# Stacked queries of the first layer by way of scratch memory: nine transfers a half in place of thirty on chip

**Profiler page.** One profiled execution on the slowest core, in us unless ns is written; L12 is line 12 of the kernel. 1 busy time (PEld: TensorE's weight loads), 2 busy tenths in 40 slices (PEclk: granted clock), 3 DMA queues, 4 the chain that ended last, 5 costly groups with the idle time before them and its releaser, 6 DMA issues.

```text
span 687.0 us, 10851 instructions
## 1 busy us (share of the span) xinstructions
PE 624.0 (91%) x3763; PEld 425.3 (62%) x3763; DVE 360.7 (52%) x658; ACT 294.3 (43%) x587; POOL 96.3 (14%) x79
## 2 busy tenths in 40 slices
PE   6999889998999988998999998998999998989795
PEld 4776665675556656675556665675557665664464
DVE  4656442756762545656752545556763445556403
ACT  2325426433455454443455454533454454523161
POOL 5331600050040020050040020050040010000000
PEclk9789999999999999999999989999999999999998
DMA  8936450025101340124101331015101340000002
GB/s 273 289 99 215 116 137 2 20 47 137 37 3 39 88 144 31 26 48 131 37 2 43 87 122 49 21 46 139 37 2 37 84 122 12 1 12 1 1 1 76
DMA packets 35279, 48.43 MB, mean 70 GB/s; under 512 B 13139, under 2 KB 17667, under 8 KB 35232
## 3 DMA queue, kind: packets, MB, share of 16 engines
q1 hardware_dynamic: 33024, 41.72, 22.0%
q0 software_dynamic: 1248, 4.72, 2.2%
q10 hardware_dynamic: 960, 1.31, 0.7%
HBM read 17.85 MB, written 9.60 MB: 40 GB/s over the span
## 4 chain that ended last, share of the span: by engine, by line
PE 70%; DVE 12%; ACT 6%; issue 6%; DMA 3%; SPq 1%; POOL 1%; ACTq 0%; DVEq 0%; POOLq 0%
PE bank L1210 50%; PE bank L1426 7%; PE bank L1143 3%; PE bank L1294 3%; DVE nmax L973 2%; DVE cmax L1077 2%; DVE nmax L1045 1%; DMA QS<-nmaxT 1%; ACT recH L751 1%; PE bank L1253 1%; PE bank L1341 1%; DMA X_sb<-in_xT 1%; PE bank L1158 1%; ACT PO L803 1%; PE bank L1354 1%
## 5 line engine op out<-in xcount | busy, mean ns | idle before, releaser
L1077 DVE TENSOR_REDUCE cmax<-bank 128x1 f32<-128x512 f32 x96 | 60.6, 680 | 18.8 <-PE bank L1210 18.7
L832 ACT ACTIVATE PO<-bank 128x384 f32<-128x384 f32 x128 | 54.0, 501 | 36.8 <-PE bank L1210 36.4
L743 ACT ACTIVATE loaded_P<-bank 128x512 f32<-128x512 f32 x80 | 43.1, 599 | 45.3 <-PE bank L1210 44.9
L658 POOL TENSOR_TENSOR XL<-X_sb,XH 128x1024 fp32r<-128x1024 f32 x8 | 19.3, 2415 | 261.0 <-ACT XH L708 261.0
L1426 PE MATMUL bank<-PO,X1N_sb 128*64 128x192 f32 x512 | 52.0, 335 | 0.0
L973 DVE TENSOR_REDUCE nmax<-bank 128x8 f32<-128x512 f32 x64 | 40.8, 681 | 20.2 <-PE bank L1210 20.1
L1210 PE MATMUL bank<-GS_sb,CAS_sb 127*128 127x512 f32 x96 | 38.4, 455 | 5.7 <-DVE cmax L1077 2.8
L1426 PEld LDWEIGHTS bank<-PO,X1N_sb 128*64 128x64 f32 x512 | 32.6, 136 | 14.3 <-issue 9.4
L1025 DVE SCALAR_TENSOR_TENSOR X_sb<-bank,bo_sb,X_sb 128x512 f32<-128x512 f32 x24 | 18.0, 749 | 41.6 <-PE bank L1210 41.5
L1210 PE MATMUL bank<-CAS_sb,GS_sb 128*128 128x384 f32 x128 | 36.5, 375 | 2.2 <-ACT PO L832 1.8
L1037 DVE TENSOR_TENSOR q1L<-bank,q1H 128x512 fp32r<-128x512 f32 x24 | 16.6, 691 | 39.8 <-ACT q1H L784 39.8
(11 more groups left out here) (178 smaller groups left out, 1313.5 us busy)
## 6 DMA issues: line engine op xcount, KB each, us to landing
QS<-q0H SPq DMA_DIRECT2D x156, 64.0 KB, 2.0
X_sb<-in_xT POOLq DMA_DIRECT2D x6, 768.0 KB, 6.4
QS<-q0L SPq DMA_DIRECT2D x64, 64.0 KB, 2.0
out_T<-x1T SPq DMA_DIRECT2D x8, 512.0 KB, 3.1
X_sb<-in_xT SPq DMA_DIRECT2D x2, 768.0 KB, 8.4
QS<-q0H ACTq DMA_DIRECT2D x20, 64.0 KB, 4.2
QS<-nmaxT SPq DMA_DIRECT2D x8, 160.0 KB
scratch_V<-early_V SPq DMA_DIRECT2D x1, 1280.0 KB, 7.4
```

Source lines behind the costliest of these rows:

```text
L658: nc.gpsimd.tensor_tensor(XL[:], X[:, 0:2, half(s)], XH[:, 0:2].bitcast(F32), ALU.subtract)\
L743: R0.read(nc.scalar.activation(P0[:, i], R0.bank("sT", s, i)[:], ACT.Exp, scale=SCALE0), "sT", s, i)
L832: R1.read(nc.scalar.activation(PCA[:, n % CSLOTS], R1.bank("csT", p, kt)[:, 0:PC], ACT.Exp, scale=SCALE1), "csT", p, kt)
L1077: R1.read(nc.vector.tensor_reduce(cmax2[:, m, s:s + 1], R1.bank("cmax", m, s)[:], axis=AX.X, op=ALU.max), "cmax", m, s)
```

**Old kernel.**

| | before |
|---|---|
| time, median of 3 | 689.76 us (687.44 to 690.03) |
| profiled execution, its own time | 688.71 us |
| its span | 687.0 us |
| TensorE matmul (PE) busy | 624.0 us (91%) |
| VectorE (DVE) busy | 360.7 us (52%) |
| ScalarE (ACT) busy | 294.3 us (43%) |
| stack transfers issued by SyncE (SPq) | 220 |
| stack transfers issued by ScalarE (ACTq) | 20 |
| data moved | 48.43 MB |

**Reference program.**

```python
q = (hidden_states @ Wq).reshape(B, Sq, HEADS, head_dim).transpose(0, 2, 1, 3)
k = (encoder_hidden_states @ Wk).reshape(B, Skv, HEADS, head_dim).transpose(0, 2, 1, 3)
v = (encoder_hidden_states @ Wv).reshape(B, Skv, HEADS, head_dim).transpose(0, 2, 1, 3)
scores = jnp.einsum('bhqd,bhkd->bhqk', q, k) / jnp.sqrt(jnp.asarray(head_dim, q.dtype))
probs = jax.nn.softmax(scores, axis=-1)
...
out = jnp.einsum('bhqk,bhkd->bhqd', probs, v)
out = out.transpose(0, 2, 1, 3).reshape(B, Sq, H)
out = out @ Wo + bo
return out + residual
```

**Change tried.** Each tile's two parts go to a new scratch tensor `Q0` in device memory (two parts of 320 rows and 512 columns), six transfers in a half. After the third tile SyncE waits for all six, and issues three transfers that each fill one of the three row segments of `QS0` for all ten pairs. The transfers that ScalarE issued in the start (`third_rows`) are gone, and TensorE waits on one semaphore.

```diff
-         ("project0", 0, 0, 0), ("project0", 0, 0, 1), ("project0", 0, 0, 2), *(("third_rows", 0, 0, t) for t in range(3)), ("values0_of", 0),
+         ("project0", 0, 0, 0), ("project0", 0, 0, 1), ("project0", 0, 0, 2), ("values0_of", 0),
...
-         ("project0", 0, 1, 2), ("third_rows", 0, 1, 0), ("handover", 0, 0), ("weights_ready",), ("project1", 0, 0, 0), ("maxima0", 0, 1, 0),
-         ("project1", 0, 0, 1), ("third_rows", 0, 1, 1), ("maxima0", 0, 1, 1), ("project1", 0, 0, 2), ("third_rows", 0, 1, 2), ("hold", 0, 5), ("maxima0", 0, 1, 2),
+         ("project0", 0, 1, 2), ("handover", 0, 0), ("weights_ready",), ("project1", 0, 0, 0), ("maxima0", 0, 1, 0),
+         ("project1", 0, 0, 1), ("maxima0", 0, 1, 1), ("project1", 0, 0, 2), ("hold", 0, 5), ("maxima0", 0, 1, 2),
...
             def project0(b, s, t):
                 R0.wait_read(sp, b, "q", s, t)
-                for j, p in enumerate(pairs_of(t)):
-                    r = slice(32 * j, 32 * j + 32)
-                    lo = q0L[r, t] if t < 2 else q0H[64 + 32 * j:96 + 32 * j, t]
-                    for seg, x in zip(SEG, (q0H[r, t], lo, q0H[r, t])):
-                        if isinstance(b, int) and seg is SEG[2]:
-                            continue
-                        sp.dma_start(QS0[seg, p].bitcast(F32), x.bitcast(F32)).then_inc(stack_here, 16)
+                rows = slice(P * t, P * t + FT[t])
+                lo = q0L[:, t] if t < 2 else q0H[FT[2]:P, t]
+                for part, x in enumerate((q0H[0:FT[t], t], lo)):
+                    sp.dma_start(scr["Q0"][part, rows], x.bitcast(F32)).then_inc(stack_out, 16)
+                if t < 2:
+                    return
+                sp.wait_ge(stack_out, (b * 2 + s) * 96 + 96)
+                for seg, part in zip(SEG, (0, 1, 0)):
+                    sp.dma_start(QS0[seg].bitcast(F32), scr["Q0"][part].rearrange("(p r) c -> r p c", p=PAIRS0))\
+                        .then_inc(stack_here, 16)
...
-            def third_rows(b, s, t):
-                act.wait_ge(q0_hi, (b * 2 + s) * 3 + (t + 1))
-                for j, p in enumerate(pairs_of(t)):
-                    act.dma_start(QS0[SEG[2], p].bitcast(F32), q0H[32 * j:32 * j + 32, t].bitcast(F32))\
-                        .then_inc(third_here, 16)
...
-                    if isinstance(b, int):
-                        pe.wait_ge(stack_here, (s + 1) * 2 * PAIRS0 * 16)
-                        pe.wait_ge(third_here, (s + 1) * PAIRS0 * 16)
-                    else:
-                        pe.wait_ge(stack_here, (u * 3 * PAIRS0 + PAIRS0) * 16)
+                    pe.wait_ge(stack_here, u * 48 + 48)
...
+    scr["Q0"] = nc.dram_tensor("scratch_Q0", [2, F, HALF], F32, kind="Internal").ap()
```

More of the change, by code:

```diff
@@ L385, in layers @@
         STORES = 16 * (2 + 4 + B)
-        keys_stored, stack_here, third_here = sem("keys_stored"), sem("stack_here"), sem("third_here")
+        keys_stored, stack_out, stack_here = sem("keys_stored"), sem("stack_out"), sem("stack_here")
         shift_here = [sem(f"shift_here{i}") for i in range(3)]
@@ L857, in _ @@
             run(act, {"split_query": split_query, "split_weights": split_weights, "tables": tables, "tokens_split": tokens_split,
-                      "context_done": context_done, "handover": handover, "split0": split0, "split1": split1, "project0": project0, "third_rows": third_rows, "shift0": shift0,
+                      "context_done": context_done, "handover": handover, "split0": split0, "split1": split1, "project0": project0, "shift0": shift0,
                       "attend0": attend0, "rec_split0": rec_split0, "rec_split1": rec_split1,
```

**Forecast.** TensorE, busy 91% of the span with an in-order queue, was taken to set the pace. Minus 2.2 us for ScalarE's issues plus 1.5 for three turns gave about 689.0 us, range 685.0 to 694.0.

**Outcome.** The kernel now needs 0.6% more time.

| | before | after |
|---|---|---|
| time, median of 8 | 688.72 us (683.79 to 690.03) | 692.31 us (690.83 to 694.41) |
| profiled execution, its own time | 688.71 us | 690.83 us |
| its span | 687.0 us | 689.1 us |
| its mean granted TensorE clock | 0.970 | 0.958 |
| TensorE matmul busy | 624.0 us | 628.1 us |

The change made the kernel slower: ratio after to before 1.006, 95% interval 1.0033 to 1.0088. Ratios here come from executions made in rounds, so they are not exactly the quotients of the medians.

A forecast was written before the change was run, and what follows sets the result against it.

The forecast's parts named there:

- no change: Whole kernel: time of about 689.0 us, within 0.5% of before, chance 0.50; faster and slower 0.25 each.
- The step that failed: Start's first half: stack needed at 44.21, some 19 us after its last subtraction, behind loads in flight; loss 0 to 1 us.
- ScalarE's issues in the start's second half: Start's second half: without ScalarE's transfer issues about 2 us go, perhaps 3 with two later pauses; minus 2.2 in the sum.
- SyncE's saved issues in the turns: Turns: SyncE's 18 us of issue per half shrinks, but it held nobody up, so nothing is gained.
- The turns' second halves: Each of three turns, second half: stack there between 237 and 241 us, needed at 239.83; 0 to 1.5 us lost, 0.5 taken.
- The strongest rival: Start and every second half: half-rate loads into 32 partitions, waits of 3 to 4 us, about 698 us; chance of slower 0.25.

**Why it came out slower.**

The prediction was 689.0 us and no change; the time was 692.31 us, 0.6% above before. That lies in the range, on the other side of the bound for "no change".

**The main cause is the stack of the start's first half.** By way of memory it arrives after TensorE is ready for it. With that one half put back on chip, and the other seven left on the new path, the kernel took 684.50 us against 688.92 of before, ratio 0.9953 (0.9918 to 0.9989), where the whole change gave 1.006 (1.0033 to 1.0088) and, measured again, 1.0022 (0.9987 to 1.0057). With the turns put back on chip instead, and the start left on the new path, the loss stayed: 1.0029 (1.0005 to 1.0053). Between 1.0022 and 0.9953 lie 0.7%, about 4.7 us; the two come from different comparisons whose intervals just touch, so this size is rough.

The traces show the mechanism. Four profiles have the whole stack of that half from memory: two of the change itself, one with matmuls added ahead of the turns, and one with the turns on chip. TensorE is ready for the stack at 43.5 to 45.3 us. In the first profile of the change the stores are issued from 24.4 to 28.1 us. The loads may only go out when all stores have landed, at 34.0 to 36.6 us in the four, and the last load lands 10.5 to 11.8 us after its issue, at 45.4 to 48.2 us. The scores were late by 0.25 and 3.5 us in the two profiles of the change, by 2.5 us with the added matmuls and by 3.6 us with the turns on chip. Behind this longest wait the granted clock was 0.50 for 8.5 us, where it is 1.00 with the stack on chip, and the time from the matmuls ahead of the scores to the first cast of layer two's input grew from 32.99 to 40.66 us. So a delay of 3.6 us cost 7.7. The Trainium skill, "TensorE: Matmul & The Clock Gate", section "HAM oscillation — how this bites in real kernels", describes this: in its kernel, which waits for a transfer between bursts of matmuls, each next burst starts at the lower rate. The trace agrees for the longest wait, with 16 matmuls where 33 fit at full clock; behind the wait of 0.25 us the clock stayed at 1.00.

**The step that failed** is the prediction's "the start's first half needs its stack at 44.21, some 19 us after its last subtraction, behind loads still in flight: 0 to 1 us". The place was named, but the sum took 0 for it: minus 2.2 for ScalarE and plus 1.5 for three turns are all that it holds. It measured 0.7 and 5.9 us in the two profiles of the change, and 7.7 us with the turns on chip. Two things were left out of it. The path was not added up with the landing times of that stretch: a landing of 2.0 us, the median of the small transfers, was used for the turn's stores, while among the start's loads, with the DMA engines fully busy at 258 to 283 GB/s, it was about 6 us from the last store's issue until the loads could go out. The kernel before had shown this: its small transfers landed after 5.1 us in the median there. Then 3.7 us of issue, 6 of stores and 11.4 from the first load's issue to the last landing make 21 us, from 24.4 to 45.4, where TensorE had begun at 44.21 before. And a wait was priced as itself, without the clock that falls behind it. That traffic of several queues meets on the same engines is also in the Trainium skill, "Trainium Kernel Development and Optimization", section "Key Constraints"; the trace agrees with the 6.3 to 6.5 us of the 256 KB stores there against their 2.0 to 2.3 us in the median of the whole kernel.

**ScalarE's issues in the start's second half: right.** The prediction took 2 to 3 us for them. TensorE's wait of 1.77 us at the maxima is gone; the stretch that held it is 2.16 us shorter at equal clock, and the next one 1.48 us shorter because its clock is 1.00 and not 0.84. With ScalarE freed and the stack kept on chip the kernel took 0.9969 of before (0.9933 to 1.0005), about 2 us less, with an interval that just holds 1.

**SyncE's saved issues in the turns: right.** They were taken at nothing, and from the last subtraction to the scores a turn's second half takes 16.15 us after and 16.14 or 16.15 before.

**The turns' second halves: the mechanism was right, the loss too large.** The prediction had the loads going out some 3.2 us after the last subtraction and the stack there 12.6 to 16.6 us after it, at a loss of 0 to 1.5 us in each of three turns. In the first turn the loads went out 3.4 us after the subtraction and the last landed 11.4 us later, 14.8 us after it and 0.6 us ahead of the scores; the intervals of matmuls there are those of before. The strongest rival, loads at half rate into 32 partitions with waits of 3 to 4 us in the start and in every second half, had the size of the start's longer waits right, but not their reason, and not the turns: the loads landed some 3 us apart, where the prediction had taken 3.7. A turn's loss measured 0 where 0.5 each were taken. That the kernel with the start's first half on chip is faster than before, with all scratch traffic in the turns, says the same.

**"No change" as the sum: wrong by two terms that pull against each other.** It was about −2 to −3.6 us in the start's second half, 0 in the turns, where +1.5 was taken, and +0.7 to +7.7 us in the start's first half, where nothing was taken and +1 at most was allowed. That the forecast came within 3.3 us is in part luck: without the loss in the turns it would have been 687.5.

What stays open is how much of the first 0.6% is scatter. The time of one kernel goes with its mean granted clock, which was 0.962 over the 8 executions of the changed kernel in the first comparison and 0.969 over those in the second. In the first profile of the changed kernel, the start is ahead of before in the end, and 5.5 us are lost in the turns, in stretches at half clock that stand elsewhere in other executions. The wait in the start's first half explains a loss in both comparisons, and taking it away turned the loss into a gain; whether the loss is 0.6% or 0.2% isn't settled. How often the wait is long isn't either: its size is known from one execution each, and the three with waits of 2.5 to 3.6 us were among the slower of their kernels.

**What to carry to other kernels.**

A trip through memory is two landings one after the other, the slowest store and then the last load, and each has to be taken from the stretch in which it happens: a store of 256 KB took 2.0 us in the median of the kernel and 6.5 among the start's loads. Check every place where the new path is used against its first reader, the start too, and put it only where the slack holds the whole chain. A wait of TensorE can cost more than its own length, as a delay of 3.6 us cost 7.7 in one execution here.

**What the hardware showed unasked.**

- Executions of the same kernel scatter with TensorE's clock. Over 25 executions of the kernel before, on one chip, spans ran from 681.6 us at a mean granted clock of 0.978 to 689.7 us at 0.962. That is more than the difference under study, and one profile each could not have settled it.
- Three transfers of 640 KB, each into one row segment of 32 partitions for all ten pairs, landed one after another at about 39.3, 42.6 and 45.4 us, some 3.1 us apart: 655,360 bytes in 3.1 us are 211 GB/s. The Trainium skill, "SBUF — State Buffer", section "Door 1: The DMA port swizzle", gives 32 partitions half of the ports and a measured 189 GB/s at 1 MiB. The rate here is of that size, and somewhat above it.
- Twenty matmuls added ahead of the loop were followed by idle times of 3.14 and 2.42 us at its next two turns, which the trace puts down to issue alone. What lies behind them was not tried.
- A wait for a transfer can stand as "issue" in the trace: the 3.16 us ended when the third load landed, to within 0.1 us.
